# Two conditioned transformer blocks on one core: layer 0's transposes set between product steps, and one feed-forward input block turned half a step later, with one low part on VectorE

**Profile.** One profiled execution on the slowest core, in us unless ns is written; L12 is line 12 of the kernel. 1 busy time (PEld: TensorE's weight loads), 2 busy tenths in 40 slices (PEclk: granted clock), 3 DMA queues, 4 the chain that ended last, 5 costly groups with the idle time before them and its releaser, 6 DMA issues.

```text
span 950.5 us, 19297 instructions
## 1 busy us (share of the span) xinstructions
PE 923.2 (97%) x7128; PEld 661.5 (70%) x7128; DVE 735.5 (77%) x1428; ACT 560.0 (59%) x1162; POOL 276.1 (29%) x262
## 2 busy tenths in 40 slices
PE   6999999999899999999999999999999999999998
PEld 4777777777544667766776776777677677756687
DVE  4988778899788788778778877887787788768253
ACT  6465555444566666566666647665665766566532
POOL 1365523322101032322313323231332223125242
PEclk9999999999999999999999999999999999999999
DMA  9744556543521223143031303403230332220010
GB/s 291 179 111 126 132 137 150 119 115 85 133 93 34 68 68 64 34 114 73 3 91 57 75 13 97 105 9 90 58 74 3 90 76 33 70 55 8 1 28 23
DMA packets 93757, 75.68 MB, mean 80 GB/s; under 512 B 44880, under 2 KB 79768, under 8 KB 93664
## 3 DMA queue, kind: packets, MB, share of 16 engines
q1 hardware_dynamic: 80760, 60.07, 24.8%
q10 hardware_dynamic: 12904, 14.38, 6.1%
HBM read 27.73 MB, written 12.61 MB: 42 GB/s over the span
## 4 chain that ended last, share of the span: by engine, by line
PE 79%; DVE 8%; SPq 4%; issue 3%; ACT 2%; DMA 2%; POOL 2%; ACTq 0%; DVEq 0%; POOLq 0%
PE bank L1374 18%; PE bank L426 14%; PE bank L1096 11%; PE bank L1393 8%; PE bank L1077 7%; PE raw_pair L1011 5%; PE bank L1379 2%; PE bank L1465 2%; DVE rowmax L1021 2%; SPq L914 2%; PE bank L336 2%; DVE amax L489 2%; DMA k_stack<-hid 1%; PE bank L1389 1%; PE bank L1637 1%
## 5 line engine op out<-in xcount | busy, mean ns | idle before, releaser
L1085 ACT ACTIVATE probs<-bank 128x512 f32<-128x512 f32 x512 | 294.0, 599 | 204.7 <-PE bank L1077 201.7
L1021 DVE TENSOR_REDUCE rowmax<-raw_pair 128x1 f32<-128x512 f32 x488 | 328.9, 685 | 102.8 <-PE raw_pair L1011 100.8
L426 PE MATMUL bank<-up_w,xs_part 128*128 128x512 f32 x768 | 191.3, 402 | 2.8 <-POOL xs_part L408 2.8
L1077 PE MATMUL bank<-q_stack,k_stack 50*128 50x512 f32 x480 | 188.0, 410 | 0.8 <-ACT probs L1085 0.8
L1011 PE MATMUL raw_pair<-k_stack,q_stack 48*128 48x512 f32 x456 | 180.5, 410 | 1.3 <-DMA k_stack<-hid 1.0
L426 PEld LDWEIGHTS bank<-up_w,xs_part 128*128 128x128 f32 x768 | 142.5, 190 | 36.4 <-POOL xs_part L408 3.6
L1495 POOL TENSOR_TENSOR hid<-scratch,hid 128x512 fp32r<-128x512 f32 x64 | 84.2, 1315 | 196.5 <-ACT hid L1491 196.5
L1096 PE MATMUL bank<-probs,v_ext 128*17 128x512 f32 x1024 | 134.7, 598 | 0.0
L1374 PE MATMUL bank<-xf_part,gate_w 64*128 64x512 f32 x384 | 118.2, 413 | 2.7 <-POOL xf_part L1294 2.6
L1077 PEld LDWEIGHTS bank<-q_stack,k_stack 50*128 50x128 f32 x480 | 85.3, 185 | 42.1 <-ACT probs L1085 21.6
L1374 PE MATMUL bank<-xf_part,hidden_w 64*128 64x512 f32 x384 | 114.4, 406 | 0.0
(11 more groups left out here) (210 smaller groups left out, 1534.9 us busy)
## 6 DMA issues: line engine op xcount, KB each, us to landing
q_stack<-split SPq DMA_DIRECT2D x48, 128.0 KB, 3.2
q_stack<-hid SPq DMA_DIRECT2D x42, 128.0 KB, 2.8
xk<-xT SPq DMA_DIRECT2D x32, 128.0 KB, 3.0
xt<-x_tok SPq DMA_DIRECT2D x32, 128.0 KB, 2.7
x_spill<-x1t ACTq DMA_DIRECT2D x32, 128.0 KB, 2.5
xa_spill<-xa ACTq DMA_DIRECT2D x32, 128.0 KB, 2.4
x_in<-xa_spill SPq DMA_DIRECT2D x8, 512.0 KB, 5.2
x_in<-x_spill SPq DMA_DIRECT2D x8, 512.0 KB, 3.9
```

Source lines behind the costliest of these rows:

```text
L426: last = nc.tensor.matmul(bank[j][:], xs_part[a][:, m % 2, k, :], up_w[w][:, k, col + j * W:col + (j + 1) * W], start=(i == 0), stop=(i == ...
L1021: nc.vector.reduce_max(rowmax[:, e + RAWS * half:e + RAWS * half + 1], raw_pair[:, half, :], AX.X) \
L1077: nc.tensor.matmul(score_bank[c % 2][:], k_rows[rows, slot, kt * P:(kt + 1) * P], q_rows[rows, slot, :], start=True, stop=True).then_inc(s ...
L1085: nc.scalar.activation(probs[:, (kt % 2) * J + j, :], score_bank[c % 2][:], ACT.Exp).then_inc(exp_done, 1)
```

**Old kernel.**

- time, median of 3 runs: 953.47 us (949.83 to 954.36)
- profiled execution: 952.3 us, span 950.5 us
- TensorE matmuls busy: 923.2 us, 97%
- VectorE busy: 735.5 us, 77%
- ScalarE busy: 560.0 us, 59%
- GpSimd busy: 276.1 us, 29%
- granted TensorE clock: 0.996

**Computes.**

```python
# layer 0: conditioned gated MLP with quantised activations and weights
ms = mean(x * x); h = x * (scale * rsqrt(ms + EPS))
val, gate = split(h @ up_w.T)                    # 2 x 1024 wide
h = val * gelu(gate)
y = act_quant(h) @ weight_quant(down_w).T + x    # 1024 -> 256
# layer 1: conditioned attention (16 heads of 16), then a gated feed-forward
x = y + a_alpha * attention(a_gamma * rmsnorm(y) + a_beta)
f_in = f_gamma * rmsnorm(x) + f_beta
out = x + f_alpha * (silu(f_in @ gate_w.T) * (f_in @ hidden_w.T) @ out_w.T + out_b)   # 256 -> 1024 -> 256
```

**Patch.** In layer 0 the two transposes no longer stand together between the down product and the second gate product: each follows a step of that gate product, the second and the fourth of six. At the last steps, where no up product is left, they stand as before. In layer 1, for the six batches that have another one following (b = 1 to 6), the transposes of block k = 0 move from half-step 7 to half-step 8, behind its scores; ScalarE applies gamma and beta to it between its two exponentials of half-step 8; and its low part is made by VectorE and no longer by GpSimd. The low part of k = 0 is VectorE's in the seventh loop batch as well. The first gate product waits for both low parts together. One GpSimd split of a later batch stands behind the other work of its half-step.

```diff
+        def turn_block_pe(pe, m, k):
+            if k == 0:
+                pe.wait_ge(xn_done, m + 1)
+                pe.wait_ge(xa_done, credited(xa_done, m))
+            block = nc.tensor.transpose(xn_bank[:, k * P:(k + 1) * P], xn[:, k * P:(k + 1) * P], ident[:])
+            if k == KD - 1:
+                block.then_inc(xn_transposed, 1)
...
         def pe_tile(pe, n):
+
+            TURN_STEPS = (1, 3)
+
...
                     last = nc.tensor.matmul(bank[j][:], xs_part[a][:, m % 2, k, :],
                                             up_w[w][:, k, col + j * W:col + (j + 1) * W],
                                             start=(i == 0), stop=(i == len(steps) - 1))
+                    if (j, part) == (1, 0) and live(n, STORE) and i in TURN_STEPS:
+                        turn_block_pe(pe, n - STORE, TURN_STEPS.index(i))
...
-            if live(n, STORE):
+            if live(n, STORE) and not live(n, UP):
                 turn_pe(pe, n - STORE)
...
-        def xf_pe(pe, c, use, normed=None):
+        def xf_pe(pe, c, use, normed=None, which=None):
             pe.wait_ge(xn3_done, 2 * c + 2)
-            for k in (0, 1) if normed else (1, 0):
+            for k in which or ((0, 1) if normed else (1, 0)):
...
+        def xf_low_dve(dve, c, use):
+            dve.wait_ge(f_in_high, c + 1)
+            dve.wait_ge(pair_free[0], credited(pair_free[0], use[0] + 1))
+            nc.vector.tensor_tensor(xf_of(c)[1][:, 0, :].rearrange("p (t n) -> p t n", t=T), x_in[:, :, 0, :],
+                                    xf_of(c)[0][:, 0, :].rearrange("p (t n) -> p t n", t=T).bitcast(f32),
+                                    ALU.subtract).then_inc(f_in_low, 1)
...
-        def xf_act(act, c, use, splits):
+        def xf_second_act(act, c, use, splits):
             act.wait_ge(affine_ready, c + 1)
             act.wait_ge(q_in_low, credited(q_in_low, splits))
             act.wait_ge(pair_full[1], use[1] + 1)
             affine_rows_act(act, c, 1)
+
+        def xf_first_act(act, c, use):
             act.wait_ge(pair_full[0], use[0] + 1)
             rounded_rows_act(act, c, 0)
             affine_rows_act(act, c, 0)
...
                 if p == ("gate", 0) and step[0] == 1:
-                    pe.wait_ge(f_in_low, credited(f_in_low, KD * c + (2 - step[2])))
+                    pe.wait_ge(f_in_low, credited(f_in_low, KD * (c + 1)))
...
                 elif h == XF_AT:
                     second()
-                    xf_pe(pe, b - 1, both(u, at["xf"]))
+                    xf_pe(pe, b - 1, both(u, at["xf"]), which=(1,) if following else (1, 0))
...
                 elif h == FFN_AT:
                     second()
+                    if following:
+                        xf_pe(pe, b - 1, both(u, at["xf"]), which=(0,))
                     values()
...
             elif h == XF_AT:
-                xf_act(act, b - 1, both(u, at["xf"]), b + 2 if following else b + 1)
+                xf_second_act(act, b - 1, both(u, at["xf"]), b + 2 if following else b + 1)
+                if not following:
+                    xf_first_act(act, b - 1, both(u, at["xf"]))
...
-                exps_act(act, b, h)
+                if following and h == FFN_AT:
+                    exp_act(act, b, 1, 0, 0)
+                    xf_first_act(act, b - 1, both(u, at["xf"]))
+                    exp_act(act, b, 1, 0, 1)
+                else:
+                    exps_act(act, b, h)
...
                 if h < HALVES:
                     maxima_dve(dve, b, h, True, 0)
+                if h == FFN_AT:
+                    xf_low_dve(dve, b - 1, both(u, at["xf"]))
                 for half in (1, 0):
                     maxima_dve(dve, b, h, True, half, slice(1, 2))
...
-                    xf_pool(pool, b - 1, both(u, at["xf"]), (1, 0))
+                    xf_pool(pool, b - 1, both(u, at["xf"]), (1,))
```

More of the change, by code:

```diff
@@ L338, in down_pe @@
             last.then_inc(down_done, 1)
+        def turn_block_pe(pe, m, k):
[5 more added lines that the diff above has]
+                block.then_inc(xn_transposed, 1)
         def turn_pe(pe, m):
-            pe.wait_ge(xn_done, m + 1)
-            pe.wait_ge(xa_done, credited(xa_done, m))
             for k in range(KD):
-                last = nc.tensor.transpose(xn_bank[:, k * P:(k + 1) * P], xn[:, k * P:(k + 1) * P], ident[:])
-            last.then_inc(xn_transposed, 1)
+                turn_block_pe(pe, m, k)
         def residual_dve(dve, m):
@@ L1947, in pool_batch @@
                     normalise_pool(pool, b, 0)
-                if following > 1 and h == SPLIT_NEXT:
-                    split_xa_pool(pool, b + 2)
                 if ffn and h == 6:
@@ L1961, in pool_batch @@
                         out_pool(pool, b - 1, p[1] // HALF, u + at["out"])
+                if following > 1 and h == SPLIT_NEXT:
+                    split_xa_pool(pool, b + 2)
         def sp_x1(sp, c):
```

**Predicted.** TensorE was taken to set the time in both layers, its matmuls busy 97% of the span, so only waits and gaps could be won. 953.5 less 2.7 (layer 0) less 1.2 (layer 1) gave 949.6 us, range 945.5 to 953.5.

**Outcome.** Slower: a run takes 0.95% more time than it did.

The changed kernel takes 960.81 us (median of 5 runs, 959.46 to 963.31); the kernel before, run beside it, takes 950.57 us (949.36 to 954.36). The ratio is 1.0095, with a 95% interval of 1.0069 to 1.0122: slower by 0.95%, about 9 us by the ratio and 10.2 us between the two medians. The prediction was 949.6 us, faster by 0.4%.

The account below looks back on a forecast made before the run.

Parts of the forecast that it names:

- The low part on VectorE: Layer 1's first gate product: about half of GpSimd's 2.52 us runs beside; some 0.2 us a batch gained, 1.2 in six.
- The late block: Layer 1's input transposes: the second block's split wait, 1.8 us in all, goes; block 0 reaches ScalarE later, delaying the gate product.
- Layer 0: Transposes set between gate-product steps: 0.2 us wait a step goes, 0.1 given back; 2.7 us in some 27 steps.
- The strongest way to the other side: Layer 1's half-steps 8 and 9: exponentials, row maxima 0.7 us later in six batches; single transposes cancel their gain; near 957 us.

**Why the prediction was wrong.**

The main cause: the change gave VectorE a subtraction of two tiles in SBUF just as GpSimd started an addition of 2.4 us, also in SBUF, and VectorE's operation did not finish until GpSimd's had. It took up to 2.58 us where it takes 0.69 alone, and TensorE's first gate product waited for it in six batches. With nothing changed but GpSimd's addition ordered behind the subtraction, the kernel took 951.10 us and not 960.81. Measured beside the whole change, the kernel before took 950.57 us.

- **The low part on VectorE.** TensorE's first gate product of the feed-forward waits for the low parts of its input, in two blocks. The prediction said that with one of the two low parts moved from GpSimd to VectorE about half of GpSimd's 2.52 us would run beside, and took 0.2 us a batch as gain. This is the step that failed: the two engines did not run beside each other, and each of six batches lost about 2 us. What stood next in GpSimd's queue was not asked: the bias addition, which used to start only when both low parts were made, moved forward by 1.2 to 1.3 us and landed on the new subtraction. The subtraction ended 0.55 to 0.56 us after the addition in six batches, and 0.55 us after GpSimd's own low part in the seventh. The Trainium skill, page "SBUF — State Buffer", section "Who interferes with whom", states that a VectorE instruction with two SBUF inputs contends with a GpSimd instruction that reads SBUF, that the ports the two share are an exclusive lock, and that the order of issue decides who blocks. By that rule the subtraction, issued 0.33 us after the addition, would run only when the addition was done and end about 0.69 us after it, an estimate from its length alone; the trace agrees in kind, with 0.56 us.
- **What the wait is worth.** TensorE's profiled wait for low parts grew by only 2.4 us in all, from 4.5 to 6.9. The batches grew by more: 2.3 us each at full clock over the kernel with layer 0's part alone (13.7 us in six), and 0.3 us each when the addition was ordered later, so the contention is worth about 2.0 us a batch, near 12 us. The time to go by is that of the gate product's last low step: it came 5.81 us after the first input transpose of a batch before, 7.79 us after it with the change, and 5.87 us with the addition ordered later (one batch each, up to the wait at full clock). VectorE's row maxima, which free TensorE's raw banks, stood behind the blocked subtraction as well.
- **The clock.** The prediction put the clock at nothing. The granted clock fell to 1.2 GHz once in each of the six batches, behind the wait in three and ahead of it in three. With idle matmuls in the wait it stayed at 2.4 GHz, and the six batches together were 3.4 us shorter in the trace, but the median (961.94 us) was not lower. It is the smaller part. The Trainium skill, page "TensorE: Matmul & The Clock Gate", section "What's actually happening", says that the gate sets the rate by how busy TensorE has been lately; the three falls behind the wait agree, as they are gone (clock 1.00) where idle matmuls fill it. Of the three falls ahead of the wait this run does not show the cause.
- **The late block.** The transposes of one input block of the feed-forward moved half a step later, behind the scores. The prediction expected the wait of these transposes for the projection's split (1.8 us in all) to go. It went, but a wait for row maxima of 2.0 us in all took its place, since the scores and raw products of half-step 8 now came sooner than VectorE was done. The first gate product started 0.6 us later after the first input transpose (4.14 and not 3.51 us). So the gain of 0.2 us a batch, 1.2 us in six, is not there even without the contention: with the addition ordered later the four batches at full clock were 0.3 us longer, which is within what batches of the same code differ between executions. The medians say more: with the addition ordered later the kernel took 951.10 us, with the low part back on GpSimd and the block still late 952.14 us, and with no change in layer 1 947.19 us, so 4 to 5 us are lost without the contention. Falls of the clock are probably the larger part of these: two runs with the addition later, at a mean clock of 0.998, took 948.32 and 948.48 us, and one with no change in layer 1, at the same clock, 946.83.
- **The seventh batch** won 2.0 us that the prediction did not count. There VectorE also makes one low part, the wait for it was 0.5 us in place of 0.7, and the clock, which fell behind this wait in the kernel before, stayed. With GpSimd making both low parts and the clock up as well, the stretch was 0.65 us longer, so most of the gain is the clock's.
- **Layer 0.** The prediction took the wait of the two transposes as 0.2 us a step, gave back 0.1 us for setting them singly, and counted 27 steps, 2.7 us. It was right in mechanism and sign, and both terms were mis-sized. The steps fell from 6.95 to 6.68 us, 0.27 and not 0.1: single transposes between long matmuls cost nothing that shows, as a step of the kernel before that had no wait took 6.69 us with the pair together. But most of it came in twelve steps and not 27, with three others of 0.24 to 0.46 us, because steps with other products beside had no such wait; together 4.3 us. Alone, this part took 947.19 us against 953.22, a gain of 6.0 us for the 2.7 forecast.
- **The strongest way to the other side** was named as VectorE's and ScalarE's new work delaying row maxima and exponentials by 0.7 us a batch, with 957 us. The place and the sign were right, the cause was not: VectorE was held up by another 1.9 us (2.58 less 0.69), and that came from GpSimd, not from the 0.7 us of work. Single transposes, the other half of that way, cost nothing. That the time came out beyond 957 us is no merit of it.

What stays open: 1.7 of the 6.0 us that layer 0's part gave alone are not in the shorter steps. Executions of the kernel before lay between 949.67 and 956.08 us; three of them, at a mean clock of 0.998, took 949.67 to 950.68 us, 2.8 to 3.9 us over the run of this part at that clock (946.83), so the rest may be scatter and clock. In the traces 3.4 us lie in six batches of layer 1 whose code is the same. Why the clock falls in some batches of the kernels with the late block even without the long wait was not tried apart; there the raw products behind the moved block waited 0.3 us for row maxima, just ahead of the fall. A GpSimd split of a later batch, which the change also set later, was not tried apart either.

**What to carry to other kernels.**

Work moved from GpSimd to VectorE is not taken off the path if GpSimd's next instruction then starts beside it and the two contend, as this subtraction with its two inputs in SBUF did with GpSimd's addition: price the moved operation by the queue that it leaves, and order GpSimd's slack work (here a bias addition that nothing soon waits for) behind it with a semaphore. Before moving work between engines look at what the freed engine starts next. And when a change has two parts, time each alone: here one gained 6.0 us (947.19 against 953.22) and the other lost about 19 (968.70 against 949.58).

**What the runs showed of the hardware that was not expected.**

VectorE's two-input subtraction of 128x512 elements takes 0.69 us alone and up to 2.63 us beside a GpSimd addition; it works both ways, as GpSimd's addition took 2.84 us and not 2.37 when it came second. TensorE's transposes of 128 columns, set singly between matmuls of 512, cost no more than in a pair: a step took 6.68 us with them single and 6.69 us with the pair. The granted clock fell to 1.2 GHz around waits of under 2 us, in six of six batches, and in the kernel before once behind a wait of 0.7 us. A fall cost 0.7 to 1.3 us where it came under dense products behind the wait, nothing where a long wait followed it, and 1.5 to 1.9 us where it came at the same place and no long wait followed (with the addition ordered later).
